# A two-layer graph transformer on one core: order of the second attention, folding by pieces, and the last norm applied after its matmul

### What does this kernel compute?

```python
# layer 1: q and k are projected by W_qkv and, per head of 64, by random_matrix (64 x 32)
q_prime = elu(q @ random_matrix) + 1.0 ; k_prime = elu(k @ random_matrix) + 1.0
# layer 2
kp = exp(k @ w_feat.T - 0.5 * sum(k * k)) / sqrt(256)
qp = exp(q @ w_feat.T - 0.5 * sum(q * q)) / sqrt(256)
denom = einsum('btm,bm->bt', qp, kp.sum(axis=1))[..., None]
kptv = einsum('btd,btm->bdm', v, kp)
y = einsum('btm,bdm->btd', qp, kptv) / (denom + 1e-08)
y = y @ w_proj.T + b_proj
# end of layer 2, on the output m of the experts
f = silu(_ln(m, ffln_g, ffln_b) @ Wf1 + bf1) @ Wf2 + bf2
out = residual + m + f
```

### Which lines change?

It has four parts. (1) In the edge stage the two folded weight blocks come in four pieces each, stored so that one piece serves one fold, and the folds stand at steps 0, 1, 4, 5 and 7 to 10 instead of 4 to 11; the cut of the third weight block is taken out of the edge loop and done in two halves behind it, and the cut of the bias rows moves too. (2) In layer two's attention the transposed kptv is multiplied by the output weights before the queries come in, and the queries are treated tile by tile, the second tile's features behind the first tile's output. (3) Wf1 is kept apart, scaled by the norm's gain and centred by its column sums. (4) The last norm is applied after the multiplication by Wf1: the raw sums are turned and multiplied in fp32, and 1/std is broadcast by a matmul and multiplied in. Some semaphores are also shared.

```diff
-FOLD_AT, TURN_AT, QUERY_AT, KEY_AT, VALUE_AT = 4, 5, 12, 14, 16
+TURN_AT, QUERY_AT, KEY_AT, VALUE_AT = 6, 12, 14, 16
+FOLD_AT = (0, 1, 4, 5, 7, 8, 9, 10)
...
# SyncE: order of the first loads
+            def load_piece(n, m):
+                a = slice(m * D, (m + 1) * D)
+                sp.dma_start(raw[:, n, a], stream[n, :, a]).then_inc(sem(f"piece{n}{m}_in"), 16)
+            load_piece(0, 0)
+            load_piece(0, 1)
             for tt in range(NT):
                 sp.dma_start(xs[:, tt, :], x[tt * P:(tt + 1) * P, :]).then_inc(sem(f"x{tt}_in"), 16)
+            load_piece(0, 2)
+            load_piece(0, 3)
-            load(0)
+            for m in range(KT):
+                load_piece(1, m)
...
# TensorE: folding
-                pe.wait_ge(sem(f"raw_in{n}"), 16)
+                pe.wait_ge(sem(f"piece{n}{m}_in"), 16)
-                    a = slice(kt * D + m * P, kt * D + (m + 1) * P)
+                    a = slice(m * D + kt * P, m * D + (kt + 1) * P)
...
# VectorE: edge loop, and behind it
-                if j in (14, 22, 31):
-                    low_block((14, 22, 31).index(j))
+                if j in (14, 22):
+                    low_block((14, 22).index(j))
...
+            low_half(OUT0, 0)
             dve.wait_ge(sem("kv_done"), nth("kv_done", 1))
...
             dve.reciprocal(degr[:, :], deg[:, :]).then_inc(sem("degr"), 1)
+            low_half(OUT0, 1)
...
# TensorE: attention of layer two
-            features(1, "q1", 2)
+            features(1, "q1", (2, 3), (0,))
...
-            for m in range(2):
-                ...  (queries turned; kptv = kf x v, 12 products of 512 columns)
-            aggregate("agg1_done", 1, 0)
-            for kt in range(KT):
-                ...  (y turned = kptv x queries, 24 products of 256 columns)
-            aggregate("agg1_done", 1, 1, (1,))
-            for tt in range(NT):
-                grouped(bank[2 + tt][:, :], token_parts(v_hi, v_lo, PROJ1, tt), "a", "y1_lo", 2).then_inc(sem("p1_done"), 1)
+            for kt in range(KT):
+                ...  (kptv turned = v x kf, 24 products of 256 columns)
+            aggregate("agg1_done", 1, 0, (0,))
+            parts = token_parts(xT_hi, xT_lo, PROJ1, 0)
+            early(bank[4][:, :], parts, "a")
+            turn_queries(0)
+            after_low(bank[4][:, :], parts, "a", "kv1_lo", 2).then_inc(sem("kvp_done"), 1)
+            grouped(bank[5][:, :], token_parts(xT_hi, xT_lo, PROJ1, 1), "a", "kv1_lo", 2).then_inc(sem("kvp_done"), 1)
+            parts = out_parts(0)
+            mm3(bank[2][:, :], *parts[0], True, False)
+            aggregate("agg1_done", 1, 0, (1,))
+            grouped(bank[2][:, :], parts[1:], "b", "y1_lo", 2, False).then_inc(sem("p1_done"), 1)
+            features(1, "q1", (2, 3), (1,))
+            aggregate("agg1_done", 1, 1, (1,))
+            turn_queries(1)
+            grouped(bank[3][:, :], out_parts(1), "a", "qp1_lo", 1).then_inc(sem("p1_done"), 1)
...
             turn("ln4", 0, True)
-            keep_clock(6, 0, st_hi[:, :])
+            keep_clock(4, 0, st_hi[:, :])
+            for kt in range(KT):
+                ins = pe.matmul(bank[0][:, 0:64], f32(ones[:, :]), wf1s[:, kt, :], start=(kt == 0), stop=(kt == KT - 1))
+            ins.then_inc(sem("wf1_sum"), 1)
...
# TensorE: last expert block and tail (turn_sums(0) also stands within the last products of tile 1)
-            turn("ln5", 0)
-            keep_clock(4, 0, st_hi[:, :])
-            router_and_f("f1_done", 2, 0, P, "ln5", 1)
-            turn("ln5", 1)
+            f1(0)
+            turn_sums(1)
+            scales(0)
+            f1(1)
+            scales(1)
             f2(4, 0, *halves_of[0])
-            router_and_f("f1_done", 2, P, 2 * P, "ln5", 2)
...
# VectorE: attention, between the two tiles' norms
                 stats("ln3", x_tiles[tt], tt, "x3", tt + 1)
+                if tt == 0:
+                    mixed1(1)
...
+                if tt == 0:
+                    low_query(1)
+                    denominator(1)
...
+            dve.scalar_tensor_tensor(out=wf1s[:, :, :], in0=bank[0][:, 0:64].unsqueeze(1).to_broadcast([P, KT, 64]),
+                                     scalar=-1.0 / D, in1=wf1s[:, :, :], op0=ALU.mult, op1=ALU.add)
             low_block(11)
...
# VectorE and ScalarE: tail
-                normalize("ln5", bank[tt][:, :], tt, xn_tiles[tt])
-            low_turned("ln5", xT_lo, xT_hi, 1)
+            stats("ln5", xn_tiles[1], 1, "sums", 2)
+            copy_turned(1)
+            scaled(0)
             residual(1)
+            scaled(1)
...
-                high_turned("ln5", xT_hi, tt)
+            copy_sums(0)
+            copy_turned(0)
+            copy_sums(1)
+            copy_f1(0)
+            copy_turned(1)
+            silu(0)
+            copy_f1(1)
+            silu(1)
```

More of the change, by code:

```diff
@@ L100 @@
 ST_FEAT, ST_RF = 0, KT * M1
-STATIC = ST_RF + KT * P
+ST_F = ST_RF + KT * E1
+STATIC = ST_F
 ROW_GNN1, ROW_PROJ1 = 0, 1
@@ L107 @@
 UNIT_ROW = 32
-NORMS = (("ln0", 2), ("z", 2), ("ln1", 2), ("h0", 2), ("ln2", 2), ("ln4", 2), ("ln5", 2))
+NORMS = (("ln0", 2), ("z", 2), ("ln1", 2), ("h0", 2), ("ln2", 2), ("ln4", 2))
+B2 = (("b2_0", 1), ("b2_1", 1))
+SHARES = (("shares0", 2), ("shares1", 1))
+SECOND = (("k1", 2), ("q1", 2))
+PAIR = (("k1", 1), ("q1", 1))
+ELU = (("q", 1), ("k", 1))
 LN = (("ln0", 2), ("ln1", 2), ("ln2", 2), ("ln3", 2), ("ln5", 2))
-CUTS = (("ln0", 2), ("fold", 4), ("q", 1), ("k", 1), ("v", 2), ("rows", 1), ("pr_a", 1), ("adj", 2), ("kv", 1), ("pr_b", 1),
+CUTS = (("ln0", 2), ("fold", 4), ("q", 1), ("k", 1), ("v", 2), ("pr_a", 1), ("adj", 2), ("kv", 1), ("pr_b", 1),
         ("z", 2), ("ln1", 2), ("h0", 2),
-        ("ln2", 2), ("sup", 2), ("k1", 2), ("q1", 2), ("kp", 1), ("v1", 2), ("qp", 1), ("kv1", 2), ("y1", 2),
-        ("ln4", 2), ("ln5", 2))
+        ("ln2", 2), ("sup", 2), ("k1", 2), ("q1", 2), ("kp", 1), ("v1", 2), ("kv1", 2), ("qp0", 1), ("y1", 2), ("qp1", 1),
+        ("ln4", 2))
 SERIES = {
+    "b2_hi": B2, "b2_lo": B2, "shares_hi": SHARES, "shares_lo": SHARES, "fs": SECOND,
+    "sq": SECOND, "sum": SECOND, "norm": PAIR, "nb": PAIR, "min": ELU, "exp": ELU,
     "bn": LN, "mv": LN, "var": LN, "rstd": LN, "xn": NORMS,
@@ L125 @@
 }
+SHARED_NAMES = {"b2_0": "b2_", "b2_1": "b2_", "shares0": "shares_", "shares1": "shares_"}
+ROUTERS = {f"{what}{n}": (what, 2 * n) for n in range(2) for what in ("top", "topi", "topf", "negmax", "score", "sum")}
 def series(name):
+    if name in ROUTERS:
+        return ROUTERS[name]
     stage, _, what = name.rpartition("_")
+    what = SHARED_NAMES.get(stage, "") + what
     before = 0
@@ L621, in down, with turn_sums @@
                     down_half(tag, i, g, j, lap)
+            def turn_sums(tt):
+                pe.wait_ge(sem("sums"), tt + 1)
+                for kt in range(KT):
+                    b = bank[(6 if kt < KT // 2 else 4) + tt]
+                    ins = pe.transpose(b[:, kt * P:(kt + 1) * P], xn[:, tt, kt * P:(kt + 1) * P], ident[:, :])
+                ins.then_inc(sem("sums_turned"), 1)
             def last_down(tag, i, g):
                 weights_ready(pe, i)
-                pe.wait_ge(sem("b2_1_lo"), 1)
-                pe.wait_ge(sem("shares1_lo"), 1)
+                pe.wait_ge(sem("b2_1_lo"), nth("b2_1_lo", 1))
+                pe.wait_ge(sem("shares1_lo"), nth("shares1_lo", 1))
                 pe.wait_ge(sem("shared_row"), 1)
@@ L636, in last_down @@
                     for m in range(KT):
+                        if tt == 1 and m == KT // 2:
+                            turn_sums(0)
                         if tt == 0 and m % 2 == 0:
@@ L709, in _ @@
             pe.wait_ge(sem("cols_in"), 16)
-            pe.wait_ge(sem(f"raw_in{RAW_STATIC % RAWS}"), nth(f"raw_in{RAW_STATIC % RAWS}", 16 * (RAW_STATIC // RAWS + 1)))
+            pe.wait_ge(sem(f"raw_in{RAW_STATIC % RAWS}"), raw_count(RAW_STATIC))
             for kt in range(KT):
-                a = slice(ST_RF + kt * P, ST_RF + (kt + 1) * P)
-                ins = pe.matmul(bank[4][:, 0:1], raw[:, RAW_STATIC % RAWS, a], colsb[:, COL_FF_B + kt:COL_FF_B + kt + 1],
+                a = slice(ST_F + kt * 64, ST_F + (kt + 1) * 64)
+                ins = pe.matmul(bank[4][0:64, 0:1], raw[:, RAW_STATIC % RAWS, a], colsb[:, COL_FF_B + kt:COL_FF_B + kt + 1],
                                 start=(kt == 0), stop=(kt == KT - 1))
@@ L735, in _, with features @@
             turned_out("q1_done", (4, 5), Q1)
-            def features(n, name, b):
+            def features(n, name, banks, tts):
                 pe.wait_ge(sem(f"{name}_lo"), nth(f"{name}_lo", 2))
-                for tt in range(NT):
+                for tt in tts:
                     for kt in range(KT):
@@ L802, in _ @@
[L802 to L815 removed]
+            for kt in range(KT):
+                for tt in range(NT):
+                    a = slice(tt * D + kt * P, tt * D + (kt + 1) * P)
+                    b = slice(tt * M1, (tt + 1) * M1)
```

(133 more changed lines are left out.)

140 lines of the change are left out of this document (72 added, 68 removed).

### What does the profiler show before the change?

One profiled execution on the slowest core, in us unless ns is written; L12 is line 12 of the kernel. 1 busy time (PEld: TensorE's weight loads), 2 busy tenths in 40 slices (PEclk: granted clock), 3 DMA queues, 4 the chain that ended last, 5 costly groups with the idle time before them and its releaser, 6 DMA issues.

```text
span 270.0 us, 4303 instructions
## 1 busy us (share of the span) xinstructions
PE 262.3 (97%) x1585; PEld 226.6 (84%) x1585; DVE 209.6 (78%) x396; ACT 135.4 (50%) x204; POOL 17.5 (6%) x30
## 2 busy tenths in 40 slices
PE   7899999999999989999999999999999999999995
PEld 6699988887776779988868989889898998989883
DVE  6999899777797678867878999996855868684074
ACT  4597756356344074596135875554345543442011
POOL 4100000000100109000020000000000000000010
PEclk9999999999999999999999999999999999999999
DMA  6894540400334219323500636874454740000002
GB/s 183 325 363 193 222 155 0 158 0 0 155 115 142 96 53 388 108 113 112 201 0 4 235 113 223 364 297 169 155 180 158 284 144 11 0 0 0 2 0 78
DMA packets 6798, 37.13 MB, mean 138 GB/s; under 512 B 1493, under 2 KB 1749, under 8 KB 2560
## 3 DMA queue, kind: packets, MB, share of 16 engines
q1 hardware_dynamic: 6640, 36.91, 37.5%
q10 hardware_dynamic: 144, 0.03, 0.1%
HBM read 36.42 MB, written 0.52 MB: 137 GB/s over the span
## 4 chain that ended last, share of the span: by engine, by line
PE 91%; DMA 3%; DVE 3%; issue 1%; POOL 1%; SPq 1%; ACT 0%; DVEq 0%; POOLq 0%
PE bank L386 21%; PE bank L387 20%; PE bank L388 20%; PE bank L454 5%; PE bank L404 4%; PE bank L393 4%; PE bank L395 3%; DMA raw<-stream 3%; PE bank L453 3%; PE bank L466 3%; PE bank L429 2%; DVE bnst L1105 1%; PE bank L652 1%; PE bank L421 1%; PE bank L873 1%
## 5 line engine op out<-in xcount | busy, mean ns | idle before, releaser
L1130 DVE TENSOR_TENSOR w_lo<-raw,w_hi 128x2048 fp32r<-128x2048 f32 x30 | 68.3, 2286 | 13.0 <-ACT w_hi L904 12.9
L904 ACT ACTIVATE w_hi<-raw 128x2048 fp32r<-128x2048 f32 x30 | 57.2, 1914 | 18.9 <-PE bank L388 18.9
L386 PE MATMUL bank<-xT_hi,w_hi 128*128 128x256 f32 x176 | 50.5, 287 | 0.0
L387 PE MATMUL bank<-xT_lo,w_hi 128*128 128x256 f32 x176 | 49.7, 282 | 0.0
L388 PE MATMUL bank<-xT_hi,w_lo 128*128 128x256 f32 x176 | 49.6, 282 | 0.0
L386 PEld LDWEIGHTS bank<-xT_hi,w_hi 128*128 128x128 f32 x176 | 33.6, 191 | 0.8 <-DVE w_lo L1130 0.3
L387 PEld LDWEIGHTS bank<-xT_lo,w_hi 128*128 128x128 f32 x176 | 33.6, 191 | 0.4
L388 PEld LDWEIGHTS bank<-xT_hi,w_lo 128*128 128x128 f32 x176 | 33.6, 191 | 0.0
L386 PE MATMUL bank<-w_hi,wide_hi 128*128 128x512 f32 x80 | 31.8, 397 | 0.0
L387 PE MATMUL bank<-w_lo,wide_hi 128*128 128x512 f32 x80 | 31.6, 395 | 0.0
L388 PE MATMUL bank<-w_hi,wide_lo 128*128 128x512 f32 x80 | 31.6, 395 | 0.0
(11 more groups left out here) (323 smaller groups left out, 562.2 us busy)
## 6 DMA issues: line engine op xcount, KB each, us to landing
raw<-stream SPq DMA_DIRECT2D x33, 1024.0 KB, 4.8
xs<-x SPq DMA_DIRECT2D x2, 256.0 KB, 3.2
rows<-rows SPq DMA_DIRECT2D x1, 512.0 KB, 9.9
rows<-rows SPq DMA_DIRECT2D x1, 256.0 KB, 5.0
out<-xs SPq DMA_DIRECT2D x1, 256.0 KB, 2.0
out<-xs SPq DMA_DIRECT2D x2, 128.0 KB, 1.8
b2s<-b SPq DMA_DIRECT2D x1, 128.0 KB, 7.3
wf2s<-wf SPq DMA_DIRECT2D x1, 128.0 KB
```

The costliest lines, as they stand in the source:

```text
L386: pe.matmul(o, a_hi, b_hi, start=first, stop=False)
L387: pe.matmul(o, a_hi, b_lo, start=False, stop=False)
L904: act.activation(w_hi[i % SLOTS][:, :], raw[:, r % RAWS, :], ACT.Copy).then_inc(sem("hi_cut"), 1)
L1130: dve.tensor_tensor(w_lo[i % SLOTS][:, :], raw[:, raw_index(i) % RAWS, :], f32(w_hi[i % SLOTS][:, :]), ALU.subtract).then_inc(sem("raw_use ...
```

### How long did it take before?

| what | value |
|---|---|
| time, median of 3 runs | 271.3 us (271.29 to 271.33) |
| profiled execution, its own time / its span | 271.78 us / 270.0 us |
| TensorE matmul busy | 262.3 us, 97% of the span |
| TensorE weight load busy | 226.6 us, 84% |
| VectorE busy | 209.6 us, 78% |
| ScalarE busy | 135.4 us, 50% |
| GpSimd busy | 17.5 us, 6% |
| chain that ended last, by engine | PE 91%, DMA 3%, DVE 3%, issue 1%, POOL 1%, SPq 1% |

### What happened to the run time?

Faster: a run takes 0.62% less time than it did.

| kernel | median, us | lowest to highest | runs |
|---|---|---|---|
| before | 271.31 | 271.29 to 271.66 | 6 |
| after | 269.84 | 269.58 to 270.45 | 6 |

The ratio of after to before is 0.9938, with a 95% interval of 0.9912 to 0.9963: the kernel is faster by 1.5 us by the medians and by 1.0 to 2.4 us by the interval. The profiled execution of after took 269.8 us with a span of 267.9 us, that of before 271.78 us with 270.0 us. The profiled execution of before was thus 0.47 us above its median, and the two traces differ by more (2.1 us of span) than the medians do (1.5 us).

A forecast was written before the change was run, and what follows sets the result against it. TensorE, 97% busy, was taken to bound the kernel almost throughout. From 271.3 us, edge stage -1.3, attention -0.1 and tail -1.2 gave 268.7 us, with a range of 267.5 to 269.9 us.

The forecast's parts named there:

- Edge stage, -1.3 us: Before the first folding matmuls: weight pieces and folds from step 0 fill TensorE's 1.02 us wait and smaller gaps; -1.3 us.
- Attention, -0.1 us: Layer two: same columns multiplied, two idle times of about 0.5 us at stake, second normalised tile unchanged; -0.1 us.
- Wf1's centring, mostly hidden: Beside layer two's attention: centring Wf1 adds one VectorE operation of an estimated 0.4 us, which mostly hides.
- Tail, -1.2 us: After the last matmul: raw sums multiplied while statistics run, scale applied afterwards, SiLU about 1.3 us earlier; -1.2 us.
- The way to the other side: Layer two's attention: second tile's longer serial chain idles TensorE 3 us, ending about 271.9 us; slower by over 0.2%: 0.05.

### Why was the prediction right in direction and too large in size?

The main cause of the gain: TensorE no longer waits for a whole weight block before it folds (1.02 us before, 0.16 after), and the chain behind the last expert product, which ends the kernel, lost a normalisation and a cut, so that SiLU starts 1.29 us earlier by itself. These two parts together, without the attention, took 269.29 us against 271.49 (ratio 0.9924). The reordered attention works against them: alone it made the kernel slower, 272.57 us (ratio 1.0034, 95% interval 1.0018 to 1.0050).

The prediction was 268.7 us as 271.3 - 1.3 - 0.1 - 1.2, within 267.5 to 269.9; measured were 269.84 us, just inside. Term by term:

- **Edge stage, -1.3 us: right mechanism, right size in the trace, somewhat less in the times.** The term was TensorE's wait of 1.02 us for the first weight block and the small gaps before it. TensorE came 1.36 us earlier out of the edge stage in the profiled execution. With this part alone the kernel took 270.70 us, 1.0 us less than before (interval 0.5 to 1.5). The term was read from one trace, in which the block landed late: in the four traces of kernels that load it whole, that wait was 1.02, 1.16, 0.20 and 0.45 us. On average over these four (24.50, 24.70, 23.90 and 23.91 us) and over the three traces with the whole edge part (23.14, 23.39 and 23.31 us), TensorE reaches the first query product 0.97 us earlier, which agrees with the times. That VectorE must lose its 2.29 us cut of the third weight block from the edge loop for this to hold was said, and it is shown: with the folding in pieces but the cut left in the loop, the kernel took 271.67 us (ratio 0.9999), and TensorE waited 0.68 us for the last one-hot rows. On the splitting itself the Trainium skill ("Perfetto Trace Analysis", DMA Optimizations) says that splitting DMAs into smaller chunks may allow some to start sooner. Here the first fold started at 6.62 instead of 10.79 us, of which only 1.4 us came through, since other work had filled most of that time; the fold also stands four steps earlier in the program and its first two pieces are loaded ahead of x, so how much of this the splitting did is not shown.
- **Attention, -0.1 us: the step that failed.** The prediction saw two waits to win, about 0.5 us each, before the query products and before the first turn of the norm. The first was a weight load's wait; between the matmuls about 0.3 us were lost there (starts at 127.97 and 128.49 us, where such products follow each other every 0.23). It then followed the durations through and had the second normalised tile come at about 140.9 us, as before. But the attention stage itself began 1.40 us earlier, so that a neutral order would have brought it at 139.5 us; it came at 140.04, and TensorE was 0.47 us worse off behind the stage. With the attention changed alone, where the stage began 0.64 us earlier than before, it came at 141.30 us, 1.04 us too late by the same count. Two things were missed. The second tile's features, exponential, turning and cut follow one another with a single short product to cover them, so TensorE waits 0.47 us for the cut queries. And by moving half of the features away from ahead of the key sums, the change uncovers the query norms, for which TensorE waited 0.56 us with the attention changed alone. Moving the second tile's queries back beside the first's, in the new order with nothing else changed, brought the time from 272.57 to 271.60 us, which shows that the late queries cause some 0.65 of the 0.9 us (by the ratios, 1.0034 and 1.0010); the rest stays with the order, which leaves TensorE less to do while the first tile is normalised (a wait of 1.20 us against 0.51).
- **Wf1's centring, mostly hidden: right.** With the last norm behind its product and Wf1 centred, and nothing else, TensorE's distance to before changed by 0.05 us from the first query product to the last expert block's bias. The prediction named only VectorE's step (0.41 us). The column sums also take TensorE 0.81 us; they stand where two of six filler products, whose results nothing uses (0.46 us together), were dropped and where TensorE had waited for the second tile, and without Wf1 beside them the router's products behind are shorter (1.39 instead of 1.55 us with the old attention).
- **Tail, -1.2 us: right.** With the norm applied behind the product, SiLU was to start about 1.3 us earlier; it started 2.22 us earlier, 0.93 of it brought along from the stages ahead, so 1.29 of its own, and the last stores 1.26. That part alone took 270.61 us, 0.9 us less (interval 0.3 to 1.5).
- **The way to the other side.** The prediction's strongest rival named the right mechanism, the second tile's longer serial chain, but at 3 us; it measured 0.9 us in the attention alone and about half a microsecond in the whole change.

So the sum was 1.1 us too hopeful. About half of that is the attention (269.84 with it, 269.29 without it); the other half is that edge and tail together gave 2.05 us in the times where the sum had 2.5.

Why does the attention cost 0.9 us by itself but only about 0.5 us in company? The intervals (0.5 to 1.4 us for the former) allow that it is the same cost, but the traces show a difference: the stage lost 1.04 us alone and 0.47 us in the whole change, and 0.49 us of the difference lies at the key sums. They start 8.85 us behind the first value product alone and 8.36 us in the whole change, because VectorE writes the query norms earlier (8.64 and 8.15 us behind it). VectorE's lead goes with the Wf1 part: it writes the key norms 2.53 to 2.58 us behind the first value product in the three kernels that have Wf1 apart, and 3.05 to 3.08 us in the five that do not. By its size, about half of that can be the shorter cut of the weight block that Wf1 left (1.48 instead of 1.75 us); the rest was not traced.

### What carries over to other kernels?

When TensorE's work is only put in another order, follow the latest tile's chain of small steps (product, exponential, turning, cut, product) from the time at which the stage now begins, and ask of each product that moves what it used to cover at its old place: here 1.4 us of features had hidden one wait and, put elsewhere, opened two. A gain in front of a stage is kept only if the engines beside TensorE can come earlier too, as the 2.29 us cut in the edge loop shows; lighten them in the same step. Time parts of a change one by one: the sum hid a part that by itself cost about as much as either of the others gave.

### What was not expected of the hardware?

The landing of the same first 1 MB weight block differs from trace to trace: in four kernels that load it whole, at the same place in the order of loads, the folds that wait for it started at 10.79, 10.98, 10.20 and 10.22 us. That spread of 0.8 us comes through whole up to the attention of layer two (the two with the early landing were 0.6 us ahead of the first there), so a term read off a single trace of the edge stage carries an error of that size. There is one trace of each kernel, so it is not shown whether the execution or the kernel makes the difference.
